# Products with means over folded gate columns, moved behind the lora transposes of the second block

**Profiler page.** One profiled execution on the slowest core, in us unless ns is written; L12 is line 12 of the kernel. 1 busy time (PEld: TensorE's weight loads), 2 busy tenths in 40 slices (PEclk: granted clock), 3 DMA queues, 4 the chain that ended last, 5 costly groups with the idle time before them and its releaser, 6 DMA issues.

```text
span 322.1 us, 6486 instructions
## 1 busy us (share of the span) xinstructions
PE 309.0 (96%) x2479; PEld 283.5 (88%) x2479; DVE 232.4 (72%) x649; ACT 169.9 (53%) x346; POOL 157.3 (49%) x154
## 2 busy tenths in 40 slices
PE   7989998999999999999999999999999999999973
PEld 5758897899989998999989998999899989999961
DVE  4866675857887877957796689677878779456765
ACT  4357656582575358454657267535753574434520
POOL 1664772576055713772185407570557144703551
PEclk9999999999999999999999999999999999999995
DMA  7589930003201240214110411033012200000001
GB/s 252 163 240 359 187 84 2 0 10 90 67 1 19 58 141 0 18 33 132 37 16 10 118 71 11 7 86 113 2 16 58 74 4 0 2 25 10 0 33 34
DMA packets 16862, 20.81 MB, mean 65 GB/s; under 512 B 3104, under 2 KB 12832, under 8 KB 16576
## 3 DMA queue, kind: packets, MB, share of 16 engines
q1 hardware_dynamic: 14800, 16.97, 20.7%
q10 hardware_dynamic: 2032, 3.44, 3.0%
HBM read 11.48 MB, written 2.63 MB: 44 GB/s over the span
## 4 chain that ended last, share of the span: by engine, by line
PE 87%; DVE 3%; ACT 3%; DMA 2%; SPq 2%; POOL 1%; issue 1%; DVEq 0%; POOLq 0%
PE psI L332 14%; PE psI L490 14%; PE psP L341 12%; PE psI L341 11%; PE psS L341 7%; PE psT L332 4%; PE psP L425 3%; PE psS L411 3%; PE psP L426 2%; PE psT L356 2%; PE psT L557 2%; PE psS L388 2%; PE psI L676 1%; PE psP L652 1%; PE psS L332 1%; DMA xin<-in_x 1%
## 5 line engine op out<-in xcount | busy, mean ns | idle before, releaser
L1555 POOL TENSOR_TENSOR rs<-ve,mhalf 128x2 f32<-128x2 f32 x30 | 21.9, 729 | 99.5 <-DVE ve L1158 99.5
L1574 POOL TENSOR_TENSOR hid_l<-r,hid_h 128x512 fp32r<-128x512 f32 x32 | 42.2, 1330 | 17.2 <-ACT hid_h L931 17.1
L490 PE MATMUL psI<-at_h,lb_h 128*128 128x256 f32 x120 | 35.3, 294 | 1.5 <-DVE at_l L1243 1.5
L926 ACT ACTIVATE r<-psI,first 128x256 f32<-128x256 f32 x60 | 25.1, 474 | 19.6 <-PE psI L490 19.5
L1251 DVE SCALAR_TENSOR_TENSOR r<-psI,nbi,r 128x256 f32<-128x256 f32 x60 | 26.1, 477 | 12.6 <-PE psI L490 12.6
L490 PE MATMUL psI<-at_l,lb_h 128*128 128x256 f32 x120 | 33.8, 282 | 0.0
L490 PE MATMUL psI<-at_h,lb_l 128*128 128x256 f32 x120 | 33.7, 281 | 0.0
L1568 POOL TENSOR_TENSOR hs_l<-hs,hs_h 128x512 fp32r<-128x512 f32 x16 | 20.9, 1304 | 24.4 <-ACT hs_h L911 23.6
L1192 DVE RECIPROCAL rec<-psP 128x256 f32<-128x256 f32 x16 | 28.0, 1752 | 2.7 <-PE psP L426 2.7
L857 ACT ACTIVATE xn<-xmid,nmr,rs 128x256 f32<-128x256 f32 x16 | 8.8, 594 | 37.4 <-POOL nmr L1559 37.4
L895 ACT ACTIVATE ex<-psS 128x512 f32<-128x512 f32 x32 | 18.3, 599 | 18.5 <-PE psS L411 18.4
(11 more groups left out here) (274 smaller groups left out, 868.0 us busy)
## 6 DMA issues: line engine op xcount, KB each, us to landing
stack<-qu_h SPq DMA_DIRECT2D x60, 64.0 KB, 2.0
xin<-in_x SPq DMA_DIRECT2D x8, 256.0 KB, 2.7
stack<-qu_l SPq DMA_DIRECT2D x30, 64.0 KB, 2.0
out<-x ACTq DMA_DIRECT2D x7, 256.0 KB, 2.0
xn<-in_xt SPq DMA_DIRECT2D x5, 256.0 KB, 2.8
raw_wi<-in_wi SPq DMA_DIRECT2D x1, 1024.0 KB, 8.8
raw_wo<-in_wo SPq DMA_DIRECT2D x1, 1024.0 KB, 12.5
kv<-in_kv SPq DMA_DIRECT2D x2, 384.0 KB, 8.7
```

Of the source, the lines that this page charges most:

```text
L490: last = mm(bank[:, k * T:(k + 1) * T], (WH, WL)[x]["lb"][:, 0, f * P:(f + 1) * P], AT[y][:, which, :], start=False, stop=q == 2, skip_gro ...
L926: last = A(R1[:, f, :], bank[:, k * T:(k + 1) * T], ACT.Relu, bias=cols[:, BI + f:BI + f + 1])
L1555: G_.tensor_tensor(rs[:, :], ve[:, :], mhalf[:, :], ALU.pow).then_inc(S(f"ln{j}_rs"), 1)
L1574: G_.tensor_tensor(HL[:, two, :], R1[:, two, :], as32(HH[:, two, :]), ALU.subtract).then_inc(S("hidl"), 1)
```

**Starting point.**

| what | value |
|---|---|
| time, median of 3 (lowest to highest) | 324.26 us (324.07 to 324.4) |
| the profiled execution's own time | 324.14 us |
| its span in the profile | 322.1 us |
| TensorE matmul busy | 309.0 us, 96% of the span |
| TensorE weight load busy | 283.5 us, 88% |
| VectorE busy | 232.4 us, 72% |
| ScalarE busy | 169.9 us, 53% |
| GpSimd busy | 157.3 us, 49% |
| chain that ended last, share of TensorE | 87% |
| mean granted TensorE clock | 0.989 |

**Reference program.**

```python
x = x + _L0_xattn_ref(_layernorm(x), ctx_768, ...)       # 16 heads, 64 keys, then relu(out @ W1 + b1) @ W2 + b2
x = x + _L0_ffn_ref(_layernorm(x), ...)                  # wi, wo, 8 experts of rank 16, top 2
x = x + _L1_xattn_ref(_layernorm(x), ctx_768, ctx_768, ...)  # one head of 256
x = x + _L1_ffn_ref(_layernorm(x), L1_ffn_weight, L1_ffn_disha)

# _L1_ffn_ref
result = jnp.einsum('bsd,od->bso', x, weight)
pooled = x.reshape(*x.shape[:-1], x.shape[-1] // r, r).sum(axis=-2)
return result + pooled @ disha
```

**Change tried.**

`fold_means()` is called in iteration 1 right behind `f_lora_transposes(f)`, ahead of `f_first(f, 0)`. VectorE's sum into the folded columns, which it waits for, goes from iteration 1 (behind `lora_low`) to the end of iteration 0, between `experts(a)` and `gates(a)`. Nothing else changes; the mean's bank, the operands and all other orders stay.

```diff
--- before.py
+++ after.py
@@ -721,6 +721,8 @@
                     a_scores(a, 1)
                 if F_:
                     f_lora_transposes(f)
+                if f == 0:
+                    fold_means()
                 if C_:
                     c_scores(c, 0)
                     c_scores(c, 1)
@@ -748,8 +750,6 @@
                     a_attend(a, 0)
                     if F_:
                         f_second(f, 0)
-                    if f == 0:
-                        fold_means()
                     if F_:
                         f_second(f, 1)
                     a_scores(a, 3)
@@ -1385,10 +1385,6 @@
                 A_, F_, C_, H_ = (v is not None for v in (a, f, c, h))
                 if F_:
                     lora_low(f)
-                if f == 0:
-                    dve.wait_ge(S("ld_wc"), 16)
-                    V.tensor_tensor(GWR[:, :, KEYS:KEYS + D], GWR[:, :, KEYS:KEYS + D],
-                                    late[:, D:2 * D].unsqueeze(1).broadcast_to([P, KC, D]), ADD).then_inc(S("wc_sum"), 1)
                 if C_:
                     weights_shift(c)
                 if H_:
@@ -1464,6 +1460,10 @@
                     statistics(3, f, X2)
                 if A_:
                     experts(a)
+                if a == 0:
+                    dve.wait_ge(S("ld_wc"), 16)
+                    V.tensor_tensor(GWR[:, :, KEYS:KEYS + D], GWR[:, :, KEYS:KEYS + D],
+                                    late[:, D:2 * D].unsqueeze(1).broadcast_to([P, KC, D]), ADD).then_inc(S("wc_sum"), 1)
                 if F_:
                     low(3, f, XTC, T_(0))
                     moments(3, f)
```

**Estimate beforehand.** The prediction took TensorE to set the time, busy 96% of the span. 1.29 us moved into idle time, less 0.2 and 0.1 us given back, made about 1.0 us gained: 323.25 us, range 322.8 to 324.1.

**Outcome.** About level: a run takes 0.35% less time than it did.

The kernel after took 323.26 us (median of 20 runs, 322.02 to 324.73), the kernel before, beside it, 324.33 us (20 runs, 323.52 to 326.79). The ratio is 0.9965, with a 95% interval of 0.995 to 0.9981: 1.07 us faster by the medians. The profiled execution of after has a span of 321.0 us, against 322.1 us.

The account below looks back on a forecast made before the run.

Parts of the forecast that it names:

- the way to the other side that I named: Second block: the sum delays the low half 0.68 us, bank waits lose the 1.29 us; 324.9 us; slower: chance 0.03.
- The two terms: Second block: first lora product perhaps 0.1 us later; next base product's bank wait, 0.2 us in the sum.

**Why the prediction was right, with two of its terms off in size.**

The main cause: 1.29 us of TensorE's work was moved from a place where TensorE was the limit into 1.50 us in which it waited for the two halves of the lora coefficients, and its operand was brought forward to be ready there. With the work left out altogether the kernel took 323.38 us, ratio 0.9963; with it in the new place 323.26 us, ratio 0.9965; both against the kernel before, which took 324.33 us beside the kernel after and 324.63 us beside the four variants told of here. Between two fixed points of the profile, the start of the second block's lora transposes and that of the transposes of the next norm behind all that the change touches, it was 15.64 us before, 14.63 us after and 14.66 us with the work left out. "The stretch" below is this one.

- **The place was free.** I forecast that the products would fit into the idle 1.50 us. They did: 0.15 us of it was left, and the first lora product started 2.10 us behind the start of the transposes, 2.11 us before. The 0.1 us that I allowed for a delay of it measured 0. With the products done twice there the kernel took 324.24 us (ratio 1.0001, 0.9978 to 1.0024) and the stretch was 15.53 us, 0.90 us more than with one pass, so the room is for one pass and little more.
- **The operand had to move too.** I forecast that the sum into the folded columns would end before the transposes and that the low half would keep its time, because VectorE waited there for ScalarE. The sum ended at 51.38 us, ahead of the transposes' end at 51.71 us. VectorE's wait shrank from 1.06 to 0.45 us, and the low half started 1.26 us behind the start of the transposes, 1.27 us before. So the way to the other side that I named, a low half held back by the sum's 0.68 us, did not come. With the products moved and the sum left behind the low half, TensorE waited 2.10 us for it, the stretch was 16.54 us, and the kernel took 326.0 us, slower than before (ratio 1.0047, 1.0018 to 1.0075).
- **VectorE's own order gave nothing.** With the sum alone moved the kernel took 324.57 us (ratio 1.0006), the stretch was 15.65 us, and the 1.50 us of idle time stayed.
- **Part of it is given back at a bank.** I forecast 0.1 to 0.25 us, and put 0.2 us into the sum, for the next base product, which waits until VectorE has read the bank it writes. It measured 0.3 us: 0.20 us of later start, and 0.10 us because the first products behind this wait came 0.34 us apart where it had been 0.24 us, which I had left out. The base product started 0.42 or 0.43 us behind the score products in all four kernels without the products in their old place (moved, moved without the sum, done twice, left out), and 0.23 us in the two with them there (before, and with the sum alone moved). So the later start comes from the work gone from the old place. The two terms missed in opposite directions, 0 for 0.1 and 0.3 for 0.2 us. That they cancel is luck: 1.29 - 0.3 is 1.0 us, as forecast, and the stretch got 1.01 us shorter.
- **It is kept to the end.** I forecast that the gain would stay, as TensorE is without idle time behind it. The profiles show no wait of TensorE for another engine from 59 to 270 us, before and after. In the two profiled executions the kernel after was 0.46 us late at the start of the stretch, by a delay that was there before the moved work, and 0.55 us early at its end; it was still 0.55 us early some 20 us later and 0.71 us early at the last stage. The 0.16 us in between are not explained: over that part six kernels (before, after and the four variants) took from 221.47 to 221.63 us. The time gained by the medians, 1.07 us, agrees with the 1.01 us of the stretch; the interval of the ratio is 0.6 to 1.6 us.

TensorE doesn't fill such a wait by itself. In the kernel before, the third group of score products, which needs ScalarE's first exponentials (ended at 51.22 us), stood behind the lora products and started at 54.26 us, while TensorE waited for the low half up to 52.76 us:

```profile
50.62 0.60 ACT L895 ACTIVATE ex<-psS 128x512 f32<-128x512 f32 x1 [2.16 <-PE psS L411]
54.26 0.40 PE L411 MATMUL psS<-stack,ks 112*128 112x256 f32 x2
```

The Trainium skill says in "TensorE: Matmul & The Clock Gate", section "Step-by-step: what each phase is for", that "the MATMULs themselves stay in program order" and only weight loads are pulled ahead. By that rule, the trace agrees: 1.50 us passed without a product while one further down had what it waits for, and only a change of the program's order filled it.

**What to carry to other kernels.**

Work that is done once, such as folding weights, can go into a wait of the engine that is the limit, and the place is found as an idle entry in that engine's own timeline which is at least as long as the work. Then look at where its operand is made: the move pays only if the operand is ready at the start of the wait, and an engine that waits there itself can make it for nothing, as VectorE did here. Take off what comes back: work that is removed may have been hiding a wait behind it, here 0.3 of 1.29 us.

**What was not expected of the hardware.**

Single executions differed by as much as the change and more, ahead of the place where the change acts. GpSimd's first power operation on 128x2 values took 1.25 us in the profiled execution after and 0.71 us in that before, and moved TensorE's first transposes by 0.65 us, of which 0.46 us was left at 50 us. In the profiled execution with the products left out the second block's lora transposes started at 52.24 us, 1.59 us later than before. There VectorE's first work on the input began at 5.11 us, when the input had landed, where it was 4.61 us, and TensorE's first eight products on data took 2.07 us with their waits, where it was 1.16 us; why is not shown. A local stretch between two fixed pieces of work is free of that: it was 15.64 us before and 15.65 us with VectorE's sum alone moved, 14.63 us after and 14.66 us with the products left out, where 12 runs against 35 left an interval of 0.25% (0.8 us) either way.

The granted clock of TensorE falls near the end, and when it does differs between executions. The windows of the kernel before, and of the kernel with the products moved and the sum left (us, time, busy time and count of PE, PEld, DVE, ACT and POOL, granted clock, DMA share, GB/s):

```profile
314.00:315.00 1.00, 0.97 (x4) 0.59 (x4) 0.67 (x4) 0.27 (x1) 0.00 (x0) 0.92 0.00 0
315.00:316.00 1.00, 1.00 (x4) 0.89 (x3) 0.50 (x2) 0.00 (x0) 0.00 (x0) 0.50 0.00 0
```

```profile
315.00:316.00 1.00, 0.85 (x4) 0.59 (x4) 0.72 (x4) 0.36 (x2) 0.00 (x0) 1.00 0.00 0
316.00:317.00 1.00, 1.00 (x5) 0.48 (x3) 0.66 (x3) 0.00 (x0) 0.00 (x0) 1.00 0.00 0
```

In the first the clock fell to 1.2 GHz (0.50) before TensorE's last three products, which took 0.63 us each; in the second they ran at 2.4 GHz (1.00) and took 0.39 to 0.45 us. In both TensorE had been partly idle before, in the waits of the last stage: busy 0.42 and 0.30 us of the two us from 312 in the first, 0.54 and 0.30 us of those from 313 in the second. In the kernel after the clock fell with only the last product left. From the first transposes of the last stage to VectorE's last operation it was 9.89 us in the profile of before, where the clock fell earliest, and 9.67 to 9.71 us in the profiles of after and of the four variants. So 0.2 us of the difference between the two profiles was not made by the change.

The products with means are two fp32 products of 384 columns, and took 1.29 us. The Trainium skill says in "FP8 and Floating Point Precision", section "TensorE Precision Notes", that true FP32 takes four passes through the array; an estimate by that page is 2 x 4 x 384 columns at 2.4 GHz, 1.28 us, and the trace agrees. It takes one column per clock, which is near what the lora products show (256 columns every 0.12 us, 288 clocks at 2.4 GHz).
